# Low rows of k moved by GpSimd's own DMAs in the first two groups of a convolutional attention kernel

## Chip, cores and metric

The kernel runs on the 8 cores of one Trainium2 chip. Each core takes one image of the batch and runs the same program; no core waits for another. The time is the device time of one execution in microseconds (us), which is that of the slowest core, and the number that counts is the median of several runs.

## The reference, cut to what matters

For one image (64 rows, 128 columns, 32 channels) the kernel computes a normalised convolutional attention, row by row, and then a scan over the columns:

```python
x = x + _L0_conv_ref(_gn(x), Wq, bq, Wk, bk, Wv, bv)
#   q, k, v = dilated 3x3 convolutions of _gn(x)
#   scores  = jnp.einsum('bhqf,bhkf->bhqk', q, k)     one 128x128 matrix per row h
#   attn    = jax.nn.softmax(scores, axis=-1)
#   out     = jnp.einsum('bhqk,bhkf->bhqf', attn, v)
x = x + _L1_conv_ref(_gn(x), w, b)
#   for each column from the right: g = relu(conv_col(column + g) + b)
```

## The kernel before, in words

Wide products are made of halves: a value is kept as a high part in half precision and a low part, the rest that the high part leaves. The 64 rows are done in 8 groups of 8 rows. For group g, with buffers chosen by g:

- TensorE convolves q and k into one PSUM bank (`conv_qk`, L943). Of the 128 partitions, 32 hold q and 32 hold k of one half of the group's rows, and the other 64 the same of the other half (index j = 0, 1).
- ScalarE evacuates the bank twice: `kk` (L468), the high part in half precision, and `qk` (L469), in float32. VectorE copies `kk` to `qq` (L787). GpSimd subtracts, `qkl = qk - qq` (L356, function `lo_qk`): the low parts of q and k.
- q and k of one row lie on different partitions, and a matmul wants its two operands on the same ones. SyncE therefore moves 32-partition blocks between partitions with DMAs of 32 KB (function `move`): first two of `kk` (L276), for `scores`; then, once `qkl` is there, for each j one `qq <- qkl` (L279, low rows of q) and one `kl <- qkl` (L280, low rows of k). The four of L279 and L280 count up one semaphore, `lo_moved[s]`.
- TensorE makes `scores` (L968), of which VectorE takes the row maximum (L799), and then `shifted_scores`: eight matmuls with `kk` and `qq` over 64 partitions (L1001), which need the two `qq <- qkl` moves; eight with `kl` (L1006), which need the two `kl <- qkl` moves; and eight that subtract the maximum (L1011). Ahead of L1001 stands one wait for `lo_moved[s]` to reach 64 a use, so for all four moves.
- ScalarE takes the exponentials `pt` and `ph` (L515, L516), VectorE their difference `pl` (L805). TensorE convolves v (`conv_v`, L911), multiplies it in (`values`, L911 into `ps_o`), and VectorE divides and adds (L766 to L780).

The order on every engine is written by hand, and each engine runs its list in order. On TensorE, group 0 goes: `conv_qk(2)` with `scores(0)` inside it, `conv_v(1)`, `shifted_scores(0)`; then group 1: `scores(1)`, `conv_qk(3)`, `shifted_scores(1)`, `conv_v(2)`, `values(0)`; and so on. On SyncE, `move(0)`, `move(1)`, `move(2)` follow each other without anything between. On GpSimd, `lo_qk(0)`, `lo_qk(1)` and `lo_qk(2)` follow each other, then `lo_qk(3)`. After the groups come the second normalisation and the scan over 128 columns, which takes the second half of the time.

Of the kernel before, what the change touches and what calls it, by code (L numbers as in the profile page):

```python
# [33 lines left out]
B, H, W, C = 1, 64, 128, 32  # L34
# [33 lines left out]
def build(nc, x_rows, x_taps, w_conv, w_scan, bias_row, out):  # L68
    with ExitStack() as ctx:
        def sb(name, shape, dt=F32):  # L70
            return ctx.enter_context(nc.sbuf_tensor(name, shape, dt))
# [4 lines left out]
        def sem(name):  # L76
            return ctx.enter_context(nc.semaphore(name))
# [24 lines left out]
        qkl = [sb(f"qkl{s}", [P, TP * W], F16) for s in range(4)]  # L102
        kl = [sb(f"kl{s}", [P, TP * W], F16) for s in range(4)]
# [117 lines left out]

        xn_done = sem("xn_done"); hi_done = sem("hi_done"); lo_done = sem("lo_done")
        qk_mm = sem("qk_mm"); v_mm = sem("v_mm"); kk_done = sem("kk_done"); qk_done = sem("qk_done"); factors = sem("factors"); qk_factors = sem("qk_factors"); qkl_done = sem("qkl_done"); qk_scales = sem("qk_scales")
        qq_done = sem("qq_done"); k_moved = [sem(f"k_moved{s}") for s in range(4)]; lo_moved = [sem(f"lo_moved{s}") for s in range(4)]
        v_done = sem("v_done"); s_mm = sem("s_mm"); max_done = sem("max_done"); shifted = sem("shifted")
        exp_done = sem("exp_done"); exp_first = sem("exp_first"); pl_done = sem("pl_done"); pl_pool = sem("pl_pool"); shifted_first = sem("shifted_first"); vh_done = sem("vh_done"); pv_mm = sem("pv_mm"); recip = sem("recip"); norm_done = sem("norm_done")
        t_mm = sem("t_mm"); resid = sem("resid"); bn2 = sem("bn2")
# [12 lines left out]
        def over_groups(eng, step):  # L240

            for g in range(NG):
                step(g, g % 4, g // 4)
# [10 lines left out]
        def exists(g):  # L254
            return not isinstance(g, int) or g < NG

        @block.sync
        def _(sp):
            def load(g):
                sp.dma_start(raw[:, g].rearrange("p t w -> p (t w)"), x_taps[g]).then_inc(raw_in[g], 16)  # L260

            for q, cols in enumerate(pieces):
                piece = x_rows[P * cols.start:P * cols.stop].rearrange("(p w) -> p w", p=P)
                sp.dma_start(xo[:, cols], piece).then_inc(x_in[q], 16)
            sp.dma_start(wtb[:], w_conv).then_inc(w_in, 16)
            for g in range(NG):
                load(g)

            def move(g, s):
                q = [slice(2 * C * j, 2 * C * j + C) for j in range(2)]
                k = [slice(2 * C * j + C, 2 * C * (j + 1)) for j in range(2)]
                sp.wait_ge(qq_done, g + 1)
                for j in range(2):
                    sp.dma_start(kk[s][q[j]], kk[s][k[j]]).then_inc(k_moved[s], 16)  # L276
                sp.wait_ge(qkl_done, g + 1)
                for j in range(2):
                    sp.dma_start(qq[s][k[j]], qkl[s][q[j]]).then_inc(lo_moved[s], 16)  # L279
                    sp.dma_start(kl[s][q[j]], qkl[s][k[j]]).then_inc(lo_moved[s], 16)  # L280


            sp.dma_start(wb[:].rearrange("p d f -> p (d f)"), w_scan).then_inc(wl_in, 16)
            sp.wait_ge(zeroed, 1)
            for row in (64, 96):
                sp.dma_start(b_row[row:row + 1, :], bias_row).then_inc(wl_in, 16)
            move(0, 0)
            move(1, 1)

            def step(g, s, quarter):  # L290
                if exists(g + 2):
                    move(g + 2, (s + 2) % 4)

            over_groups(sp, step)

            for chunk in range(NCH):
                if chunk < NCH - 1:

                    sp.wait_ge(out_done, chunk + 1)
                else:  # L300

                    sp.wait_ge(last_out, SETS)
                sp.dma_start(out[chunk], og[:, chunk % 2]).then_inc(stored[chunk % 2], 16)
            for s in range(2):

                sp.wait_ge(stored[s], 16 * (NCH // 2))

        @block.gpsimd
        def _(pool):
# [42 lines left out]
            def lo_qk(g, s):  # L352

                pool.wait_ge(qq_done, g + 1)
                pool.wait_ge(qk_done, g + 1)
                nc.gpsimd.tensor_tensor(qkl[s][:], qk[s % 2][:], qq[s][:], ALU.subtract).then_inc(qkl_done, 1)  # L356

            for g in range(2):
                lo_qk(g, g)
# [25 lines left out]
            def step(g, s, quarter):  # L385
                if exists(g + 2):
                    lo_qk(g + 2, (s + 2) % 4)
                if g == 1:
                    split_scan_weights()
# [518 lines left out]
        def _(pe):  # L908
# [64 lines left out]

            def shifted_scores(g, s, quarter):

                pe.wait_ge(lo_moved[s], quarter * 64 + 64)
                if not isinstance(g, int) or g >= 1:
                    pe.wait_ge(exp_done, g)
                else:
                    pe.wait_ge(qk_done, 2)  # L980
                if g == NG - 1:
                    pe.wait_ge(max_done, g + 1)
                    for j, done in enumerate((shifted_first, shifted)):
                        both, rows = slice(2 * C * j, 2 * C * (j + 1)), slice(2 * C * j, 2 * C * j + C)
                        for tp in range(TP):
                            cols = slice(W * tp, W * tp + W)
                            nc.tensor.matmul(ps_t[:, j, tp, :], kk[s][both, cols], qq[s][both, cols],
                                             start=(tp == 0), stop=False, skip_group_check=True)
                        for tp in range(TP):
                            cols = slice(W * tp, W * tp + W)  # L990
                            nc.tensor.matmul(ps_t[:, j, tp, :], kl[s][rows, cols], qq[s][rows, cols],
                                             start=False, stop=False, skip_group_check=True)
                        for tp in range(TP):
                            last = nc.tensor.matmul(ps_t[:, j, tp, :], nmax[s % 2][:, j, tp:tp + 1].to_broadcast([P, P]), identb[:],
                                                    start=False, stop=(tp == TP - 1), skip_group_check=True)
                        last.then_inc(done, 1)
                    return
                for tp in range(TP):
                    for j in range(2):
                        both, cols = slice(2 * C * j, 2 * C * (j + 1)), slice(W * tp, W * tp + W)  # L1000
                        nc.tensor.matmul(ps_t[:, j, tp, :], kk[s][both, cols], qq[s][both, cols],  # L1001
                                         start=(tp == 0), stop=False, skip_group_check=True)
                for tp in range(TP):
                    for j in range(2):
                        rows, cols = slice(2 * C * j, 2 * C * j + C), slice(W * tp, W * tp + W)
                        nc.tensor.matmul(ps_t[:, j, tp, :], kl[s][rows, cols], qq[s][rows, cols],  # L1006
                                         start=False, stop=False, skip_group_check=True)
                pe.wait_ge(max_done, g + 1)
                for j in range(2):
                    for tp in range(TP):  # L1010
                        last = nc.tensor.matmul(ps_t[:, j, tp, :], nmax[s % 2][:, j, tp:tp + 1].to_broadcast([P, P]), identb[:],  # L1011
                                                start=False, stop=(tp == TP - 1), skip_group_check=True)
                last.then_inc(shifted, 1)
# [53 lines left out]
            def step(g, s, quarter):  # L1067
                s2 = s % 2
                if g >= NG - 2:
                    return  # L1070
                if g == 0:
                    conv_qk(2, 2, lambda: scores(0, 0, 0))
                    conv_v(1, 1)
                    shifted_scores(0, 0, 0)
                    return
                scores(g, s, quarter)
                if exists(g + 2):
                    conv_qk(g + 2, (s + 2) % 4)
                if not isinstance(g, int) or g >= 2:
                    to_rows(g - 2, s2)  # L1080
                shifted_scores(g, s, quarter)
                if g == NG - 3:
                    scores(g + 1, (s + 1) % 4, (g + 1) // 4)
                conv_v(g + 1, (s + 1) % 4)
                if not isinstance(g, int) or g >= 1:
                    values(g - 1, 1 - s2)

            over_groups(pe, step)
            shifted_scores(NG - 2, (NG - 2) % 4, (NG - 2) // 4)
            scores(NG - 1, (NG - 1) % 4, (NG - 1) // 4)  # L1090
            to_rows(NG - 4, 0)
# [162 lines left out]
```

## Time and profile before

| | us |
|---|---|
| median of 3 runs | 140.97 (140.73 to 141.1) |
| the profiled execution | 141.2 |
| its span on the slowest core, core 1 | 139.4 |
| spans of the other seven cores | 137.7 to 138.7 |
| attention groups on core 1, from the first `conv_qk` to the last `values` | about 15 to 66 |
| scan on core 1 | about 70 to 139 |

The profile follows one execution. The span runs from the first to the last instruction of a core; 1.8 us of the execution lie outside it. Times in rows are microseconds from the start of the span, and L with a number is the line of the kernel. PE is TensorE, PEld its weight load, DVE VectorE, ACT ScalarE, POOL GpSimd; SPq is SyncE's issue of a DMA. What stands in brackets at the end of a row is the idle time of the engine just before, and what ended it.

### The profile page before, as it was taken

The numbers are of one execution on the slowest core, as the hardware profiler recorded it, in microseconds if no ns is written. First come the engines' busy times: TensorE is split into PE (matmuls) and PEld (weight loads), VectorE is DVE, ScalarE is ACT, GpSimd is POOL, SyncE is SP. The second block draws the span as 40 slices with busy tenths as digits, with TensorE's granted clock in tenths as the row PEclk, the third lists the DMA queues.
The fourth block names the chain that finished last, engine by engine and source line by source line (L and its number), as shares of the span: only waits on it lengthen the run. The fifth ranks groups of instructions, "written<-read, shape, count | busy, mean of one in ns | idle before, by whom it ended". The sixth has DMA issues, their size and how long they took to land.

```text
span 139.4 us, 4526 instructions; the slowest of 8 cores (137.7 to 139.4 us)
## 1 busy us (share of the span) xinstructions
PE 119.7 (86%) x1833; PEld 83.4 (60%) x1833; DVE 101.5 (73%) x407; ACT 90.2 (65%) x166; POOL 35.3 (25%) x67
## 2 busy tenths in 40 slices
PE   4718999799999999984149999999999999999981
PEld 1113254556758767863147868677776868777660
DVE  6767916686998988969676777777777777777762
ACT  4007768799999759674079979795876859442000
POOL 6910424304823113260012031312112221300200
PEclk9999999999999999999555555555555555555555
DMA  4999201111111111100000001010101010010101
GB/s 138 156 298 328 108 0 52 47 56 43 38 35 49 40 51 32 42 0 0 5 0 0 7 0 44 0 39 5 39 5 39 2 36 10 5 39 5 39 0 39
DMA packets 5640, 6.51 MB, mean 47 GB/s; under 512 B 1138, under 2 KB 4084, under 8 KB 5620
## 3 DMA queue, kind: packets, MB, share of 16 engines
q1 hardware_dynamic: 5620, 6.23, 15.4%
q8 instruction: 14, 0.23, 0.8%
q14 instruction: 6, 0.05, 0.1%
HBM read 3.57 MB, written 1.08 MB: 33 GB/s over the span
## 4 chain that ended last, share of the span: by engine, by line
PE 65%; DVE 9%; ACT 8%; DMA 7%; issue 6%; SPq 2%; POOL 1%; ACTq 0%; DVEq 0%; POOLq 0%
PE ps_s L1157 8%; PE ps_t L1157 8%; PE ps_qk L943 7%; DMA xo<-x_rows 5%; PE ps_v L1157 4%; PE ps_o L1157 4%; PE ps_qk L1157 4%; PE ps_x L1157 4%; PE ps_v L911 3%; PE ps_t L1110 2%; ACT ph L516 2%; PE ps_s L1110 2%; PE ps_o L911 2%; DMA kl<-qkl 2%; PE ps_s L923 2%
## 5 line engine op out<-in xcount | busy, mean ns | idle before, releaser
L356 POOL TENSOR_TENSOR qkl<-qk,qq 128x512 f16<-128x512 f32 x8 | 9.3, 1160 | 25.4 <-ACT qk L469 17.4
L563 ACT ACTIVATE res<-xo,wtb 64x128 f32<-64x128 f32 x16 | 8.2, 510 | 5.7 <-POOL og L416 5.5
L799 DVE TENSOR_REDUCE nmax<-ps_s 128x8 bf16<-128x1024 f32 x8 | 9.7, 1215 | 0.8 <-PE ps_s L968 0.7
L535 ACT ACTIVATE xlh<-xo,bi,sc 64x128 f16<-64x128 f32 x15 | 9.1, 606 | 1.6 <-DVE bi L860 1.3
L409 POOL TENSOR_TENSOR xll<-xl,xlh 128x136 f16<-128x136 f32 x8 | 3.5, 441 | 25.5 <-ACT xl L535 25.5
L535 ACT ACTIVATE xl<-xo,bi,sc 64x128 f32<-64x128 f32 x16 | 9.6, 602 | 0.2
L482 ACT ACTIVATE gst<-gst,eps 128x1 f32<-128x1 f32 x2 | 0.6, 296 | 13.6 <-DVE gst L624 13.6
L923 PE MATMUL ps_s<-xl 128*128 128x512 f16 x16 | 7.6, 630 | 2.1 <-DVE xl L647 2.1
L805 DVE TENSOR_TENSOR pl<-pt,ph 128x1024 f16<-128x1024 f32 (+1 forms) x8 | 8.8, 1094 | 0.7 <-ACT ph L516 0.6
L515 ACT ACTIVATE pt<-ps_t,s_scale 128x1024 f32<-128x1024 f32 x7 | 7.9, 1128 | 2.1 <-PE ps_t L1011 2.0
L416 POOL TENSOR_TENSOR og<-og,res 128x264 f32<-128x264 f32 x7 | 5.2, 740 | 13.7 <-ACT og L574 13.6
L468 ACT ACTIVATE kk<-ps_qk,bqk,scales 128x512 f16<-128x512 f32 x7 | 5.5, 786 | 4.8 <-PE ps_qk L943 4.4
L911 PE MATMUL ps_v<-wh,xh 128*128 128x64 f16 x96 | 8.1, 193 | 0.4 <-DVE vl L774 0.4
L752 DVE TENSOR_TENSOR xl<-xn,xh 128x512 f16<-128x512 f32 x8 | 6.3, 793 | 2.6 <-ACT xh L458 2.6
L911 PE MATMUL ps_v<-wh,xl 128*128 128x64 f16 x96 | 8.0, 193 | 0.0
L911 PE MATMUL ps_v<-wlo,xh 128*128 128x64 f16 x96 | 8.0, 193 | 0.0
L516 ACT ACTIVATE ph<-ps_t,s_scale 128x1024 f16<-128x1024 f32 x7 | 7.9, 1126 | 0.0
L404 POOL TENSOR_TENSOR xrl<-xr,xrh 128x128 f16<-128x128 f32 x7 | 2.9, 421 | 17.6 <-ACT xr L535 17.6
L943 PE MATMUL ps_qk<-xh,wh 128*128 128x512 f16 x21 | 6.4, 416 | 0.0
L943 PE MATMUL ps_qk<-xh,wlo 128*128 128x512 f16 x21 | 6.3, 415 | 0.0
L917 PE MATMUL ps_x<-parts,same 128*128 128x60 f32 (+1 forms) x4 | 1.3, 418 | 5.7 <-DVE parts L617 5.7
L911 PEld LDWEIGHTS ps_v<-wh,xh 128*128 128x128 f16 x96 | 5.1, 98 | 1.3 <-DVE vl L774 0.7
(287 smaller groups left out, 433.1 us busy)
## 6 DMA issues: line engine op xcount, KB each, us to landing
raw<-x_taps SPq DMA_DIRECT2D x8, 256.0 KB, 8.3
out<-og SPq DMA_DIRECT2D x8, 132.0 KB, 1.8
xo<-x_rows SPq DMA_DIRECT2D x3, 256.0 KB, 3.0
kk<-kk SPq DMA_DIRECT2D x16, 32.0 KB, 1.9
qq<-qkl SPq DMA_DIRECT2D x16, 32.0 KB, 1.9
kl<-qkl SPq DMA_DIRECT2D x16, 32.0 KB, 1.9
wtb<-w_conv SPq DMA_DIRECT2D x1, 289.0 KB, 7.2
xo<-x_rows SPq DMA_DIRECT2D x2, 128.0 KB, 6.3
```

What stands on the lines that cost most here:

```text
L356: nc.gpsimd.tensor_tensor(qkl[s][:], qk[s % 2][:], qq[s][:], ALU.subtract).then_inc(qkl_done, 1)
L515: nc.scalar.activation(pt[s2][:], ps_t[:], ACT.Exp, scale=s_scale[:])
L516: nc.scalar.activation(ph[s2][:], ps_t[:], ACT.Exp, scale=s_scale[:]).then_inc(exp_done, 1)
L535: return nc.scalar.activation(to, columns(frm, chunk, odd), ACT.Identity, bias=bi2[frm, 0:1], scale=sc2[frm, 0:1])
L563: nc.scalar.activation(late[to, :, t0:t0 + COLS], columns(frm, chunk, 1), ACT.Identity, bias=bv[frm])
L752: nc.vector.tensor_tensor(xl[s][:, :, DIL:DIL + W], xn[:, s % 2], xh[s][:, :, DIL:DIL + W], ALU.subtract).then_inc(lo_done, 1)
L799: nc.vector.tensor_reduce(nmax[s][:], ps_s[:], AX_X, ALU.max, negate=True).then_inc(max_done, 1)
L805: nc.vector.tensor_tensor(pl[s][:, halves], pt[s][:, halves], ph[s][:, halves], ALU.subtract).then_inc(pl_done, 1)
L911: last = nc.tensor.matmul(out_ap, lhsT, rhs, start=(n == 0), stop=(n == len(pairs) - 1))
L923: nc.tensor.matmul(ps_s[:, 0].rearrange("p t w -> p (t w)"), xl[3][:, 0, 0:P], xl[3][:, :, 0:W], start=True, stop=True)
L943: last = nc.tensor.matmul(conv_bank(g), w_[:, d, for_qk], x_[s][:, :, DIL * d:DIL * d + W], start=(w_ is wh and x_ is xh and d == 0), stop ...
L1157: mm = nc.tensor.matmul(acc(n), w_[:, d, :], state[:, d:d + width], start=False, stop=last and d == 1, skip_group_check=True)
```

## The change

In groups 0 and 1 the two `kl <- qkl` moves leave SyncE's list. GpSimd issues them itself, on its own queue, right after its subtraction, and first waits for that subtraction to be done. They count up a semaphore of their own, `kl_first[s]`. On TensorE the wait ahead of L1001 asks for 32 less in the buffers 0 and 1, so for the two `qq <- qkl` moves alone, and a new wait for `kl_first[s]` stands between the matmuls with `kk` and those with `kl` in these two groups. Groups 2 to 7 are moved as before.

```diff
             for j in range(2):
                 sp.dma_start(qq[s][k[j]], qkl[s][q[j]]).then_inc(lo_moved[s], 16)
-                sp.dma_start(kl[s][q[j]], qkl[s][k[j]]).then_inc(lo_moved[s], 16)
+                if g >= 2:
+                    sp.dma_start(kl[s][q[j]], qkl[s][k[j]]).then_inc(lo_moved[s], 16)
...
             nc.gpsimd.tensor_tensor(qkl[s][:], qk[s % 2][:], qq[s][:], ALU.subtract).then_inc(qkl_done, 1)
+            if g < 2:
+                pool.wait_ge(qkl_done, g + 1)
+                for j in range(2):
+                    pool.dma_start(kl[s][2 * C * j:2 * C * j + C], qkl[s][2 * C * j + C:2 * C * (j + 1)]).then_inc(kl_first[s], 16)
...
-        pe.wait_ge(lo_moved[s], quarter * 64 + 64)
+        pe.wait_ge(lo_moved[s], quarter * 64 + (64 if s >= 2 else 32))
...
+        if g < 2:
+            pe.wait_ge(kl_first[s], 32)
         for tp in range(TP):
```

SyncE's list of moves for groups 0 and 1, before (the digit after a tile is its buffer, here the group):

```order
L279 DMA qq0<-qkl0 32x512 [waits qkl_done]
L280 DMA kl0<-qkl0 32x512
L279 DMA qq0<-qkl0 32x512
L280 DMA kl0<-qkl0 32x512
L276 DMA kk1<-kk1 32x512 [waits qq_done]
L276 DMA kk1<-kk1 32x512
L279 DMA qq1<-qkl1 32x512 [waits qkl_done]
```

and now:

```order
L279 DMA qq0<-qkl0 32x512 [waits qkl_done]
L279 DMA qq0<-qkl0 32x512
L276 DMA kk1<-kk1 32x512 [waits qq_done]
L276 DMA kk1<-kk1 32x512
L279 DMA qq1<-qkl1 32x512 [waits qkl_done]
```

The second `qq0` move comes one place earlier, and the moves of group 1 two places earlier.

GpSimd's list at the same place, after the change (before, the three L357 rows, there L356, stood behind each other):

```order
L357 TENSOR_TENSOR qkl0<-qk0,qq0 128x512 [waits qk_done,qq_done]
L361 DMA kl0<-qkl0 32x512 [waits qkl_done]
L361 DMA kl0<-qkl0 32x512
L357 TENSOR_TENSOR qkl1<-qk1,qq1 128x512 [waits qk_done,qq_done]
L361 DMA kl1<-qkl1 32x512 [waits qkl_done]
L361 DMA kl1<-qkl1 32x512
L357 TENSOR_TENSOR qkl2<-qk0,qq2 128x512 [waits qk_done,qq_done]
```

Two DMAs now stand ahead of the subtraction of group 1, and two more ahead of that of group 2.

TensorE's list at `shifted_scores(0)`, after the change:

```order
L1006 MATMUL ps_t<-qq0,kk0 128x128 [waits qk_done,lo_moved0]
L1006 MATMUL ps_t<-qq0,kk0 128x128 x7
L1013 MATMUL ps_t<-qq0,kl0 128x128 [waits kl_first0]
L1013 MATMUL ps_t<-qq0,kl0 128x128 x7
L1018 MATMUL ps_t<-identb,nmax0 128x128 [waits max_done]
```

The wait for `kl0` has moved behind the first eight matmuls; lines from here on are 5 or 7 higher than before.

## Rows read from the trace of the kernel before

**Rows 1.** The page's head, and TensorE's busy tenths in 40 slices.
```profile
span 139.4 us, 4526 instructions; the slowest of 8 cores (137.7 to 139.4 us)
PE   4718999799999999984149999999999999999981
```

**Rows 2.** Cores: span and granted TensorE clock of the two slowest.
```profile
core 1: 139.4 us, clock 0.736
core 5: 138.7 us, clock 0.737
```

**Rows 3.** Chain of waits in order of time: start, duration, what.
```profile
20.21 1.17 POOL qkl L356
23.19 2.67 DMA kl<-qkl
```

**Rows 4.** Timeline of SyncE's issues, core 1: start, duration, what.
```profile
21.39 0.51 SPq L279 DMA_DIRECT2D qq<-qkl  x1
21.94 0.58 SPq L280 DMA_DIRECT2D kl<-qkl  x1
23.81 1.73 SPq L276 DMA_DIRECT2D kk<-kk  x2
```

**Rows 5.** Timeline of TensorE, core 1.
```profile
24.86 0.25 PE L911 MATMUL ps_v<-wh,xl 128*128 128x64 f16 x3
25.91 0.40 PE L1001 MATMUL ps_t<-qq,kk 64*128 64x128 f16 x8 [0.80 <-DMA kl<-qkl]
26.24 0.40 PE L1006 MATMUL ps_t<-qq,kl 32*128 32x128 f16 x8
26.57 0.62 PE L1011 MATMUL ps_t<-identb,nmax 128*128 128x128 bf16 x8
29.82 0.40 PE L1006 MATMUL ps_t<-qq,kl 32*128 32x128 f16 x8
31.00 0.26 PE L911 MATMUL ps_v<-wh,xh 128*128 128x64 f16 x3 [0.22 <-DVE vl L774]
35.34 0.40 PE L1001 MATMUL ps_t<-qq,kk 64*128 64x128 f16 x8
```

**Rows 6.** Timeline of ScalarE, core 1: the first exponential.
```profile
27.22 1.12 ACT L515 ACTIVATE pt<-ps_t,s_scale 128x1024 f32<-128x1024 f32 x1 [0.83 <-PE ps_t L1011]
```

**Rows 7.** Stretches: length, busy PE, PEld, DVE, ACT, POOL, PEclk, DMA share, GB/s.
```profile
27.20:37.40 10.20, 9.82 (x166) 6.37 (x166) 8.01 (x12) 10.15 (x14) 3.99 (x6) 1.00 0.17 50
36.77:51.90 15.13, 15.12 (x285) 10.84 (x285) 14.01 (x26) 12.60 (x19) 4.50 (x5) 1.00 0.15 42
```

**Rows 8.** Landing of `kl` moves issued at 21.94, then at 23.19, core 1.
```profile
DMA to landing us min/median/max: 1.9/1.9/1.9
...
DMA to landing us min/median/max: 2.7/2.7/2.7
```

**Rows 9.** DMA queues, core 1, 23.25 to 23.50: packets, MB, share of 16 engines.
```profile
q8 instruction: 1, 0.02, 27.9%
```

**Rows 10.** Core 0: queues of 22.25 to 22.50, landing of `kl` issued at 22.07, TensorE.
```profile
q8 instruction: 1, 0.02, 36.0%
...
DMA to landing us min/median/max: 3.0/3.0/3.0
...
25.16 0.40 PE L1001 MATMUL ps_t<-qq,kk 64*128 64x128 f16 x8 [1.20 <-DMA kl<-qkl]
```

**Rows 11.** Timeline of GpSimd, core 1.
```profile
23.18 1.16 POOL L356 TENSOR_TENSOR qkl<-qk,qq 128x512 f16<-128x512 f32 x1 [1.81 <-ACT qk L469]
25.73 1.16 POOL L356 TENSOR_TENSOR qkl<-qk,qq 128x512 f16<-128x512 f32 x1 [1.40 <-ACT qk L469]
34.25 0.29 POOL L372 TENSOR_SCALAR cst_w<-b_row 1x128 f16<-1x128 f32 x1 [0.19 <-POOL qkl L356]
```

**Rows 12.** Timeline of VectorE, core 1.
```profile
21.45 0.69 DVE L752 TENSOR_TENSOR xl<-xn,xh 128x512 f16<-128x512 f32 x1 [1.74 <-ACT xh L458]
26.14 1.29 DVE L752 TENSOR_TENSOR xl<-xn,xh 128x512 f16<-128x512 f32 x1 [0.90 <-ACT xh L458]
```

More of the change, by code:

```diff
@@ L223, in build @@
         qk_mm = sem("qk_mm"); v_mm = sem("v_mm"); kk_done = sem("kk_done"); qk_done = sem("qk_done"); factors = sem("factors"); qk_factors = sem("qk_factors"); qkl_done = sem("qkl_done"); qk_scales = sem("qk_scales")
-        qq_done = sem("qq_done"); k_moved = [sem(f"k_moved{s}") for s in range(4)]; lo_moved = [sem(f"lo_moved{s}") for s in range(4)]
+        qq_done = sem("qq_done"); k_moved = [sem(f"k_moved{s}") for s in range(4)]; lo_moved = [sem(f"lo_moved{s}") for s in range(4)]; kl_first = [sem(f"kl_first{s}") for s in range(2)]
         v_done = sem("v_done"); s_mm = sem("s_mm"); max_done = sem("max_done"); shifted = sem("shifted")
```

## The prediction, made before the change was run

> **What bounds the kernel now.** I read the page first: the span is 139.4 us on core 1 and TensorE is nearly always busy: its slices of 3.49 us dip at the start, to 7 tenths in the one from 24.4 to 27.9, and from 59 to 73 us [rows 1]. Core 1 is the slowest by 0.7 us [rows 2], so I argue on it. Next I read the chain of waits in order of time around the first group. It goes from GpSimd's subtraction (1.17 us) over SyncE's four move issues to one DMA, the second `kl <- qkl` of group 0, 2.67 us from issue to landing [rows 3]. The reader is to see that a DMA stands in the chain only here and at the loads.
>
> The timelines show the price of it. `conv_v(1)` begins its last three matmuls at 24.86 and ends at 25.11; L1001 starts at 25.91, after 0.80 us of idle TensorE put down to that `kl` move; then come L1006 at 26.24 and L1011 at 26.57 [rows 5]. So eight matmuls in a row cost about 0.33 us. ScalarE waited 0.83 us for L1011 and takes the first exponential at 27.22 [rows 6]. From there ScalarE is busy 10.15 of 10.20 us up to 37.4, and then TensorE 15.12 of 15.13 us up to 51.9 [rows 7]: two full engines in turn. Whatever the first exponential gains or loses is handed on to the end. No more than 0.80 us can be gained here, because before 25.11 TensorE has other work.
>
> Why did that move take 2.67 us? The `kl` move issued at 21.94 landed in 1.9 us, the one issued at 23.19 in 2.7 [rows 8]. Just after the later issue a single packet of a queue of kind "instruction" starts, of 0.02 MB, which fills 27.9% of 16 engines times 0.25 us, so 1.12 us of one DMA engine [rows 9]. On core 0 that packet takes 36.0%, so 1.44 us, the move lands in 3.0 us and TensorE idles 1.20 us [rows 10]. A longer packet, a later landing. SyncE's two issues that follow take 1.73 us instead of about 1.2 [rows 4]. I read this as one DMA engine that holds its share of every move until the instruction packet is through.
>
> **The change, part by part.** SyncE loses four issues of about 0.58 us. The second `qq0` move takes the place of the first `kl0` move, so it is issued at 21.94 [rows 4] and lands 1.9 us later, at 23.84 [rows 8]. L1001 then waits for nothing that is later than TensorE itself and starts at 25.11, 0.80 earlier. The `kk1` moves go out near 22.75 instead of 23.81, so even if the instruction packet holds them as it held the `kl` move (2.67 us), the second (issued near 23.35) lands at about 26.0; `scores(1)` wants it at 26.3 at the earliest. No cost there.
>
> GpSimd gets, for group 0, one wait and two DMAs. The wait for its own subtraction costs what such a wait costs later on GpSimd, 0.19 us [rows 11]; the subtraction ends at 21.38 [rows 3], so the first DMA starts at 21.57. No row of before shows a DMA issued by GpSimd. I bound d, the time that one holds GpSimd, by SyncE's issue, 0.51 us [rows 4], and by twice that subtraction, 2.3 us; I take 1.0 us, nearest to GpSimd's pass over 128x512, 1.16 us [rows 11], as its list is software of the same engine. After the issue I add what SyncE's move needs, 1.9 - 0.58 = 1.32 us, to land. The second `kl0` move is then issued at 22.57, leaves GpSimd at 23.57 and would land at 24.89. But the instruction packet starts in the window from 23.25 to 23.50 [rows 9] and it belongs to the program's position, which nothing ahead of it moves. The DMA leaves GpSimd behind it, so one of its 16 shares is held as the old move's was, and it lands when that one did, at 23.19 + 2.67 = 25.86.
>
> The Trainium skill ("DMA: Bandwidth & Descriptors", section "Issuing engines are not separate DMA queues") says that DMAs of SyncE, ScalarE and GpSimd all run on the same 16 engines and that a second issuer saves issue time only. By that rule a queue of GpSimd's own does not pass the held engine, which is the sum here; with engines of its own the move would land at 24.89 and the sum would be rival A. No run shown so far has a GpSimd DMA to test it on.
>
> Sum for the held case: L1001 runs from 25.11 to 25.44 under the wait; L1006 starts at 25.91 instead of 26.24: **0.33 us gained**. The order of shares behind the packet may put the landing up to 0.2 us to either side, so 0.13 to 0.53.
>
> Group 1: the next subtraction started at 23.18 [rows 11]; now it waits for two DMAs, to 21.57 + 2.0 = 23.57, ends at 24.73, and with 0.19, two DMAs of 1.0 and 1.32 its second `kl1` lands at 28.24. TensorE wants it for L1006 at 29.82 [rows 5] less the gain, near 29.5: covered, with 1.2 us to spare. Without that cover each microsecond is paid by `conv_v(2)`, which has 0.22 us of slack [rows 5]. In general this landing is 24.24 + 4d. The subtraction of group 2 moves from 25.73 to 26.9; its moves are wanted by TensorE for L1001 at 35.34 [rows 5] and are issued by a SyncE that has less to do. Cost nothing.
>
> The profiled execution of 141.2 us becomes 140.87; it lies 0.23 above the median, so for the median I forecast **140.64**.
>
> **The rivals.** *A, fully hidden.* GpSimd's moves pass ahead of the instruction packet or are not held by it. For: 24.89 is well before the 25.44 at which L1006 would want it. Against: the packet starts near 23.4 and the second DMA leaves GpSimd about then. It gives the whole 0.80: 140.17. Up to d = 1.27 an unheld move is in time (21.57 + 2d + 1.32 = 25.43).
>
> *B, GpSimd becomes the bound: slower.* If one DMA holds GpSimd for long, the landing of `kl1` at 24.24 + 4d passes 29.82 + 0.22 = 30.04, from d = 1.45 on; TensorE then waits in `shifted_scores(1)` with `conv_v(2)`, `values(0)` and everything else queued behind. At d = 1.75 the landing is 31.24, 1.2 us late, less some 0.2 that ScalarE's lead absorbs: 1.0 us lost, 141.97. For: four factors of d. Against: it needs an issue 2.5 times as long as SyncE's.
>
> *C, a wait in place of the wait.* VectorE and GpSimd hold each other up: the same VectorE subtraction took 0.69 us at 21.45 and 1.29 at 26.14, beside GpSimd's pass from 25.73 to 26.89 [rows 11, 12]. If GpSimd's two DMAs hold it likewise for 2.0 us, `xl` ends at 24.1, the copy to `qq1` behind it slips by about 2 us and `scores(1)` gets its `kk1` moves near 27.2, as late as today; or VectorE comes first and the moves land 0.7 later, near the old time. Either way nothing is left: 140.97. So it is too if the gain is swallowed by any other wait of the first two groups.
>
> The Trainium skill ("SBUF — State Buffer", section "SBUF: two separate sides") says that a VectorE operation with two SBUF inputs shuts out only a GpSimd operation that reads SBUF, and that one in a two-port mode keeps GpSimd from writing descriptors. The row at 26.14 agrees with the first half (GpSimd's pass reads); by it the DMAs would be held by the short copy alone, which makes C less likely.
>
> **How the numbers follow.** Held case 0.40, A 0.25, B 0.22, C 0.13. A measurement tells 0.3%, 0.42 us, from no change. Faster: nearly all of A (0.25) and a quarter of the held case (0.10), 0.35. Same: the rest of the held case (0.30), C less a little (0.11), together 0.41. Slower: B and the little of C, 0.24. The forecast itself sits inside the "same" band. The range reaches down to A, 140.17 less 0.07 of scatter, 140.1, and up to 141.8, short of B's 141.97, leaving out about half of B and little else. The held case alone is 140.4 to 140.9.
>
> **What would show it.** Two GpSimd issues after each of the first two subtractions, with their duration d; L1001 at 25.11 with no idle; a wait of about 0.5 us ahead of the matmuls with `kl`; the first exponential near 26.9; the instruction packet still near 23.4. If that wait is gone, A; if group 1's matmuls with `kl` wait, B; if VectorE's `xl` near 21.5 is long, C. I am wrong altogether if the DMAs hold GpSimd for over 1.45 us or if the gain at 27 us is not there at 70.

## The result, and the profile after

The changed kernel takes 140.03 us in the median of 6 runs (139.6 to 140.44), the kernel before 140.86 (140.33 to 141.1): a ratio of 0.9934, 95% interval 0.9911 to 0.9956. It is 0.8 us faster, where the prediction had 140.64 and a range from 140.1.

Each run also gives the span of every core. Their mean over eight cores and all runs scatters less than the slowest core, so the experiments below are compared by it too. In a few runs the cores of one die took longer at a lower granted clock; ratios and mean spans leave these runs out, medians do not.

The page of the changed kernel (slowest core now core 6): head, TensorE's busy tenths in 40 slices, and the queue that is new.
```profile
span 138.5 us, 4526 instructions; the slowest of 8 cores (136.5 to 138.5 us)
PE   4718999999999999984339999999999999999992
...
q0 software_dynamic: 128, 0.13, 0.3%
```

The slice that stood at 7 tenths in [rows 1] is at 9 tenths: the hole in TensorE's work at the first group is gone or small. Which of the two, the timeline of core 6 around `shifted_scores(0)` tells (start, duration, what, idle time before; L1006, L1013 and L1018 are the L1001, L1006 and L1011 of before, L520 is L515).
```profile
21.54 1.14 SPq L279 DMA_DIRECT2D qq<-qkl  x2
21.60 0.69 DVE L757 TENSOR_TENSOR xl<-xn,xh 128x512 f16<-128x512 f32 x1 [1.74 <-ACT xh L463]
21.83 1.21 POOL L361 DMA_DIRECT2D kl<-qkl  x2 [0.31 <-POOL qkl L357]
22.86 1.98 SPq L276 DMA_DIRECT2D kk<-kk  x2
23.32 1.15 POOL L357 TENSOR_TENSOR qkl<-qk,qq 128x512 f16<-128x512 f32 x1 [0.28 <-ACT qk L474]
25.53 0.40 PE L1006 MATMUL ps_t<-qq,kk 64*128 64x128 f16 x8 [0.28 <-DMA qq<-qkl]
25.86 0.40 PE L1013 MATMUL ps_t<-qq,kl 32*128 32x128 f16 x8
26.85 1.11 ACT L520 ACTIVATE pt<-ps_t,s_scale 128x1024 f32<-128x1024 f32 x1 [0.32 <-PE ps_t L1018]
```

On this core TensorE still waits 0.28 us, now for a `qq` move. On core 0 the wait is the one that the prediction expected:
```profile
23.49 0.40 PE L1006 MATMUL ps_t<-qq,kk 64*128 64x128 f16 x8
24.75 0.40 PE L1013 MATMUL ps_t<-qq,kl 32*128 32x128 f16 x8 [0.86 <-DMA kl<-qkl]
```

GpSimd's two issues take 1.21 us together. Over both groups (durations in ns: min/median/max; then the landing of the four) they are cheap to issue and not always quick to land:
```profile
L361 POOL DMA_DIRECT2D kl<-qkl x4: 498/509/712, 21.8 to 25.3; - x4
...
DMA to landing us min/median/max: 1.7/1.8/3.1
```

To compare kernels I count from the start of the first subtraction on each core (L356, now L357), since the loads ahead of it end at different times on different cores. The first exponential then starts at 7.17 us before and 6.63 after, the scan's first step at 50.59 and 50.01, the span ends at 119.09 and 118.09 (means of the eight cores of the two profiled runs). So 0.54 us comes in at the first group and is carried, undiminished, to the scan. Another 0.4 us comes in behind that, in a place that the change doesn't touch.

That place is SyncE's last instructions. Its wait for the last store, the branch behind it and its last semaphore, before (ns of one, then start of the first and the last):
```profile
L306 SPq EVENT_SEMAPHORE  x1: 17/17/17, 138.6 to 138.6; - x1
...
L69 SPq COMPARE_BRANCH  x1: 33/33/33, 139.0 to 139.0; - x1
...
L69 SPq EVENT_SEMAPHORE  x1: 17/17/17, 139.3 to 139.3; - x1
```
and after:
```profile
L307 SPq EVENT_SEMAPHORE  x1: 17/17/17, 138.0 to 138.0; - x1
...
L69 SPq COMPARE_BRANCH  x1: 33/33/33, 138.1 to 138.1; - x1
...
L69 SPq EVENT_SEMAPHORE  x1: 17/17/17, 138.4 to 138.4; - x1
```

Before, 0.46 us pass between the landed store and the branch, on all eight cores; after, 0.06, on all eight. Nothing is waited for there that a row names. The records of that stretch on core 1 (136.77 to 139.05) hold packets of the store's queue alone:
```profile
q1 hardware_dynamic: 144, 0.14, 17.4%
```

### The profile page after: what moved, and what is told of

It is laid out like the page before. It is cut to its first block, busy times and chain, and to the rows that moved or that the text cites. A ratio compares the mean times of both kernels' runs of the same rounds, so it can differ in the third digit from the quotient of the medians.

```text
span 138.5 us, 4526 instructions; the slowest of 8 cores (136.5 to 138.5 us)
## 1 busy us (share of the span) xinstructions
PE 120.9 (87%) x1833; PEld 83.6 (60%) x1833; DVE 101.5 (73%) x407; ACT 89.9 (65%) x166; POOL 37.6 (27%) x71
## 4 chain that ended last, share of the span: by engine, by line
PE 68%; DVE 9%; ACT 8%; DMA 7%; issue 5%; SPq 1%; POOL 1%; ACTq 0%; DVEq 0%; POOLq 0%
PE ps_s L1164 8%; PE ps_t L1164 8%; PE ps_qk L948 7%; PE ps_o L1164 5%; PE ps_v L1164 5%; PE ps_qk L1164 5%; PE ps_x L1164 4%; DMA xo<-x_rows 4%; PE ps_v L916 3%; DMA qq<-qkl 2%; PE ps_t L1117 2%; ACT ph L521 2%; PE ps_o L916 2%; PE ps_s L1117 2%; PE ps_s L928 2%
## 5 line engine op out<-in xcount | busy, mean ns | idle before, releaser
L357 POOL TENSOR_TENSOR qkl<-qk,qq 128x512 f16<-128x512 f32 x8 | 9.3, 1160 | 22.3 <-ACT qk L474 14.0
L520 ACT ACTIVATE pt<-ps_t,s_scale 128x1024 f32<-128x1024 f32 x7 | 7.9, 1123 | 1.6 <-PE ps_t L1018 1.5
L948 PE MATMUL ps_qk<-xl,wh 128*128 128x512 f16 x21 | 6.1, 401 | 0.0
```

Of the source, the lines that this page charges most:

```text
L520: nc.scalar.activation(pt[s2][:], ps_t[:], ACT.Exp, scale=s_scale[:])
L948: last = nc.tensor.matmul(conv_bank(g), w_[:, d, for_qk], x_[s][:, :, DIL * d:DIL * d + W], start=(w_ is wh and x_ is xh and d == 0), stop ...
```

## Theories and experiments

My theory after the result: the gain is two things, some 0.45 us at the first group, where the split wait and the earlier `qq` move let TensorE start sooner behind a packet that still holds the moves, and 0.4 us at the end, where SyncE stalls once at a fixed place in its program, which four instructions fewer move out of the way. The rivals: GpSimd's queue is what brings the first part; the end hangs on GpSimd's queue being in use, or on chance; and the packet has no part in it.

All runs in one table. The fourth column is the mean span over cores and runs against that of the kernel before on the same chip, with the standard error; the last is the start of the first exponential after the first subtraction (before: 7.17).

| run | median us | ratio, 95% interval | mean span, us | first exponential |
|---|---|---|---|---|
| sync_padded | 140.51 | 0.9973 (0.9952 to 0.9994) | -0.45 ± 0.06 | 6.92 |
| sync_longer_before | 140.14 | 0.9960 (0.9931 to 0.9988) | -0.37 ± 0.07 | 7.16 |
| split_wait | 140.86 | 1.0000 (0.9973 to 1.0026) | -0.16 ± 0.06 | 6.91 |
| sync_reordered | 140.25 | 0.9958 (0.9927 to 0.9988) | -0.38 ± 0.07 | 6.86 |
| gpsimd_one_wait | 140.05 | 0.9955 (0.9927 to 0.9983) | -0.60 ± 0.06 | 6.80 |
| gpsimd_group0 | 139.97 | 0.9932 (0.9905 to 0.9959) | -0.61 ± 0.05 | 6.89 |
| changed_again | 140.39 | 0.9945 (0.9913 to 0.9976) | -0.79 ± 0.07 | 6.69 |
| sync_reordered_longer | 139.94 | 0.9937 (0.9903 to 0.9970) | -0.69 ± 0.07 | 6.75 |
| packet_early_before | 140.72 | 1.0005 (0.9980 to 1.0031) | -0.39 ± 0.08 | 6.23 |
| packet_clear_before | 142.09 | 1.0093 (1.0057 to 1.0129) | +0.55 ± 0.18 | 6.23 |
| packet_clear_after | 139.36 | 0.9902 (0.9863 to 0.9941) | -1.44 ± 0.08 | 6.14 |
| reordered_packet_clear | 142.36 | 1.0107 (1.0058 to 1.0155) | +0.61 ± 0.09 | 6.14 |

The last column is from one profiled run each, and two runs with the same program up to there (sync_padded, changed_again) differ by 0.23, so differences of 0.2 in it say little by themselves.

### The end of SyncE's program

**sync_padded**: the changed kernel, longer again by what it had lost. Two of these waits make one instruction: the trace has 79 records of SyncE before, 75 in the changed kernel and 79 here.
```diff
             over_groups(sp, step)
+            for _ in range(8):
+                sp.wait_ge(qkl_done, 1)
```


> The changed kernel with eight waits on SyncE that are long met (ahead of the store loop), four instructions, so that its program is as long as that of before. Theory (the 0.4 us at the end hang on the length of SyncE's program): the stretch from the last store's issue to the end of the span is 2.6 us again on every core, time 140.45. Rival (they come from GpSimd's own queue being in use, or chance): it stays at 2.2, time 140.05. The first exponential is at 6.63 after the first subtraction's start by both.

Measured: the 0.4 us are back. Store landed, branch, on its slowest core:
```profile
L309 SPq EVENT_SEMAPHORE  x1: 17/17/17, 137.3 to 137.3; - x1
...
L69 SPq COMPARE_BRANCH  x1: 38/38/38, 137.8 to 137.8; - x1
```
The gap is 0.47 us on all eight cores, the mean span 0.34 ± 0.10 us longer than the changed kernel's (-0.45 against -0.79 in changed_again, each against the kernel before on its own chip), and GpSimd's queue is in use as in the changed kernel. The rival falls.

**sync_longer_before**: the kernel before, made longer still; the same edit with `range(16)`.

> The kernel before with sixteen long-met waits more on SyncE ahead of its store loop (eight instructions more than before, twelve more than the changed kernel); nothing else. Theory (SyncE stalls once for some 0.4 us at a fixed place in its program, wherever that comes in time): the place now comes among the stores, where SyncE waits for og anyway, so the 0.46 us ahead of its last branch is gone and the stretch from the last store's issue to the end is 2.2 us, as in the changed kernel, though the program is longer; mean span over the cores 0.4 us under before's, time 140.45. Rival (the more instructions, the longer the end): 2.6 us or more, time 140.9 or more.

Measured:
```profile
L308 SPq EVENT_SEMAPHORE  x1: 17/17/17, 138.3 to 138.3; - x1
...
L69 SPq COMPARE_BRANCH  x1: 38/38/38, 138.4 to 138.4; - x1
```
Eight instructions more and the gap is gone (0.06 us, as in the changed kernel), the mean span 0.37 us shorter and the kernel faster, with the first exponential where it was (7.16). So it is not the length but the place: SyncE stalls for some 0.4 us at one position of its program, and it costs only where nothing else is being waited for. Counted in SyncE's records, that position is just ahead of the 77th wherever the stall shows: the branch before and in sync_padded (the 77th of 79), the last semaphore in gpsimd_group0 below (the 77th of 77). The changed kernel has no 77th, and here it is the issue of a store, which comes after 5.9 us of waiting anyway. What SyncE does in that time no row shows.

### The first group

**split_wait**: the wait alone; all moves are SyncE's, in the old order.
```diff
-                    if g >= 2:
-                        sp.dma_start(kl[s][q[j]], qkl[s][k[j]]).then_inc(lo_moved[s], 16)
+                    sp.dma_start(kl[s][q[j]], qkl[s][k[j]]).then_inc(kl_first[s] if g < 2 else lo_moved[s], 16)
...
-                if g < 2:
-                    pool.wait_ge(qkl_done, g + 1)
-                    for j in range(2):
-                        pool.dma_start(kl[s][2 * C * j:2 * C * j + C], qkl[s][2 * C * j + C:2 * C * (j + 1)]).then_inc(kl_first[s], 16)
```


> SyncE issues all moves in the order of before; only the wait of shifted_scores is split, so the kk matmuls of groups 0 and 1 wait for the two qq moves and the kl matmuls for the two kl moves. Theory (the split wait is the gain, the queue is not): the first exponential comes 0.3 us earlier after the start of the first subtraction than in before (7.17 us, mean of the eight cores), to about 6.85, because the kl matmuls still wait for the fourth move. Rival (GpSimd's own issue is the gain): no more than 0.1. The last store's issue to the end of the span stays at 2.6 us, as SyncE's program is as long as before. Time about 140.55 by the theory, 140.8 by the rival, before at 140.86.

Measured: 0.16 us in the mean span, 0.26 at the first exponential, nothing in the time of the slowest core. That is less than the 0.3 expected, because the third move, a `qq`, is held as well as the fourth: on all eight cores L1001 waits for it. Core 0:
```profile
24.46 0.40 PE L1001 MATMUL ps_t<-qq,kk 64*128 64x128 f16 x8 [0.58 <-DMA qq<-qkl]
```

**sync_reordered**: as split_wait, but SyncE issues `qq`, `qq`, `kl`, `kl` (the new lines alone; GpSimd's lines are gone as there).
```diff
+                    if g >= 2:
+                        sp.dma_start(kl[s][q[j]], qkl[s][k[j]]).then_inc(lo_moved[s], 16)
+                if g < 2:
+                    for j in range(2):
+                        sp.dma_start(kl[s][q[j]], qkl[s][k[j]]).then_inc(kl_first[s], 16)
```


> SyncE alone moves everything, in groups 0 and 1 in the order qq, qq, kl, kl, with the split wait; GpSimd issues nothing. It tells the order from the queue. Theory (the last kl is issued at the same time as before, so the packet holds it as before): first exponential 0.3 us earlier than before's 7.17 after the first subtraction's start, no more than with the split wait alone; mean span over the cores 0.2 us under before's, end at 2.6 us. Rival (getting qq out early is what counts, whoever issues): 0.5 earlier, mean span 0.45 under before's, as with GpSimd's queue.

Measured: 0.38 us in the mean span, near the rival's 0.45 and twice what I expected. That is 0.22 ± 0.09 more than split_wait, on another chip; the first exponential of the one profiled run is only 0.05 earlier than there. The rows show how the order can count: with `qq` issued ahead of the packet, L1001 starts without a wait on six of the eight cores, so the eight matmuls go under the wait for `kl`.

**gpsimd_one_wait**: the changed kernel with the wait for `kl_first` ahead of all sixteen matmuls.
```diff
                 pe.wait_ge(lo_moved[s], quarter * 64 + (64 if s >= 2 else 32))
+                if g < 2:
+                    pe.wait_ge(kl_first[s], 32)
...
-                if g < 2:
-                    pe.wait_ge(kl_first[s], 32)
                 for tp in range(TP):
```


> The changed kernel, but the kk matmuls of groups 0 and 1 wait for GpSimd's kl moves too, ahead of all sixteen. Theory: the last of the four moves sets the start and all sixteen matmuls follow it, so the first exponential is 0.3 us later than in the changed kernel's forms (6.6 to 6.9 after the first subtraction), about 7.1, nearly as before; what is left of the gain is the end (2.2 us), mean span 0.45 us under before's, time 140.5. Rival (the split is worth nothing once GpSimd issues, since qq comes last): first exponential 6.7, mean span 0.85 under before's, time 140.1.

Measured: 0.60 us, between the theory's 0.45 and the rival's 0.85. Of it 0.4 are the end's, so 0.2 is left at the first group without the split. Against changed_again the split is worth another 0.19 ± 0.09, on two chips; in the last column, with its scatter, it does not show.

**gpsimd_group0**: GpSimd moves `kl` of group 0 only (the conditions `g < 2` become `g == 0`).

> GpSimd moves kl of group 0 alone, with the split wait there; group 1 is as before. Theory: all of the gain ahead of the scan is group 0's, so the first exponential is 0.5 us earlier than in before (6.6 us after the first subtraction's start) and stays so to the start of the scan. Of the end, SyncE now issues two DMAs fewer than before and two more than the changed kernel: if the stretch from the last store's issue to the end goes by steps with the length of SyncE's program, it is 2.2 or 2.6 us, nothing between. Time 140.35 (end at 2.6) or 139.95 (end at 2.2). Rival (group 1's moves matter too): the first exponential 0.5 earlier, the second 0.3 or less.

Measured: the first exponential at 6.89, where 6.6 was expected, and all later ones as much earlier (the second at 12.31, 12.59 before), so the rival falls. The mean span gains 0.61, and the end is neither 2.2 nor 2.6 us but 2.44. "Nothing between" was wrong: the stall now stands between SyncE's last two instructions, where 0.24 of it still counts (2.44 against 2.20). From the branch on:
```profile
L69 SPq COMPARE_BRANCH  x1: 33/33/33, 138.5 to 138.5; - x1
L69 SPq DRAIN  x1: 7/7/7, 138.7 to 138.7; - x1
L69 SPq EVENT_SEMAPHORE  x1: 17/17/17, 139.1 to 139.1; - x1
```
Less the 0.16 gained at the end, 0.45 is left, as much as with both groups (0.45 ± 0.06 in sync_padded): as far as the scatter tells, all of it comes from group 0, and in group 1 the moves had time to spare.

**changed_again** and **sync_reordered_longer** (sync_reordered with the sixteen waits of sync_longer_before), on one chip.

> The changed kernel, on the chip of this call. Theory: mean span 0.85 us under before's, 140.0 us, 2.2 us from the last store's issue to the end; first exponential between 6.6 and 6.9 after the first subtraction, and qq or kl as the move that TensorE waits for changes from core to core. Rival (the first comparison was a lucky one): 0.4 us under before's.

> SyncE alone moves everything, in the order qq, qq, kl, kl with the split wait, and has the sixteen waits more. GpSimd issues nothing. Theory: order and split give 0.4 us, the place of SyncE's stall another 0.4, so that the mean span is 0.8 us under before's and within 0.15 of the changed kernel's: nothing of the gain needed GpSimd's queue. Rival (GpSimd's queue is worth something of its own): 0.2 us or more behind the changed kernel. Time 140.05 by the theory.

Measured: -0.79 ± 0.07 with GpSimd's queue, -0.69 ± 0.07 without; with the end at 2.6 us in both it was -0.45 (sync_padded) and -0.38 (sync_reordered). GpSimd's own queue is worth 0.10 ± 0.09 us in this kernel by the pair on one chip: not told apart from nothing, and hardly more than 0.3. Order, split and the place of SyncE's stall bring the rest.

### The packet

**packet_early_before**: the kernel before, with tiny matmuls where TensorE is idle.
```diff
             keep_warm(WARM[0])
+            for _ in range(36):
+                nc.tensor.matmul(ps_s[0:16, 0, 0, 0:16], xl[3][:, 0, 0:16], xl[3][:, 0, 0:16], start=True, stop=True)
```


> The kernel before with 36 tiny matmuls (16x16) more behind the first keep_warm stretch, where TensorE is idle; their 72 instructions bring every instruction packet of TensorE's earlier in its program, the first of them to about 18.5 us, ahead of the moves of group 0. Theory (the packet holds the moves): the four moves land in 1.9 us each, the last at about 25.1 in the times of core 1, the first exponential comes about 0.75 us earlier than in before (6.4 us after the first subtraction's start), time about 140.1. Rival (the move is slow for its place in the queue): first exponential unchanged at 7.17, time 140.9.

Measured: the first part as expected and more. The first exponential comes 0.94 us earlier, on every core between 6.21 and 6.25, and L1001 has no idle time ahead of it. On core 1, where the first subtraction starts at 19.89, the queues from 19.20 to 19.60, the landing of the second `kl` move, then TensorE:
```profile
q8 instruction: 1, 0.02, 14.1%
...
DMA to landing us min/median/max: 1.9/1.9/1.9
...
24.79 0.40 PE L1001 MATMUL ps_t<-qq,kk 64*128 64x128 f16 x8
...
58.65 0.40 PE L987 MATMUL ps_t<-qq,kk 64*128 64x128 f16 x4 [0.49 <-DMA kl<-qkl]
```
The last row is where part of the gain went. A later packet, brought forward by the same 72 instructions, now falls on the moves of group 7, where TensorE waits 0.49 us for `kl`: the queues from 55.50 to 56.50, and the landing of the `kl` move issued there.
```profile
q8 instruction: 1, 0.02, 8.9%
...
kl<-qkl SPq DMA_DIRECT2D x1, 32.0 KB, 3.3
```
Of the 0.94 us, 0.56 reaches the scan's start. In the mean span 0.39 is left, in the slowest core's time nothing that can be measured; the rest of that loss I did not follow, and its cause stays open.

**packet_clear_before**: the same with `range(90)`.

> As with 36 tiny matmuls, but 90 of them (180 instructions, 2.65 us of TensorE time between 6.0 and 8.7 us, where it is idle): worked out from the instructions that stood ahead of each packet in before, the packets should then fall about 17 us ahead of the first subtraction and at 6, 14, 21, 27, 34.5 us behind it, none between 0 and 5 us nor between 35.6 us and the last kl move of group 7, where the 36 had put one (0.49 us of waiting for kl there). Theory: the 0.9 us that the first exponential gains is now kept to the start of the scan; mean span 0.9 us under before's, time 140.0. Rival (some later stage takes it whatever the packets do): mean span 0.4 under before's again, time 140.6.

Measured: wrong sign. The first packet is off the moves of group 0 (6.23), but the next one now starts 5.2 to 5.5 us behind the subtraction, and there it holds the second `kk` move of group 1. Core 3, the slowest: the queues from 24.40 to 24.70, the landing of that `kk` move, and the timeline:
```profile
q8 instruction: 1, 0.02, 28.8%
...
DMA to landing us min/median/max: 3.7/3.7/3.7
...
27.09 0.39 PE L968 MATMUL ps_s<-kk,qq 32*128 32x128 f16 x8 [1.78 <-DMA kk<-kk]
27.41 1.46 PE L943 MATMUL ps_qk<-xh,wh 128*128 128x512 f16 x3
...
34.29 0.82 PE L943 MATMUL ps_qk<-xh,wh 128*128 128x512 f16 x3
```
and the stretch behind it (columns as in [rows 7]):
```profile
28.00:32.00 4.00, 4.00 (x30) 1.60 (x28) 2.81 (x4) 2.29 (x5) 0.00 (x0) 0.65 0.18 54
```
TensorE idles 1.78 us and then runs the next convolution at a granted clock of 0.65 instead of 1.00, so partly at 1.2 GHz: three matmuls in 1.46 us where later ones take 0.82. On five of the eight cores the clock fell like this (0.57 to 0.71 in the same stretch, behind waits of 1.22 to 1.78 us); on the other three it stayed at 1.00 behind waits of 1.22 to 1.26, and core 6, one of them, took 137.4 us instead of 140.6. In reordered_packet_clear below a core kept 1.00 behind a wait of 1.93 us, so the length of the wait alone does not tell which. I had looked for the packet among group 1's `qq` and `kl` moves, which had time to spare, and not at its `kk`.

**packet_clear_after** and **reordered_packet_clear**: the same 90 matmuls in the changed kernel, and in sync_reordered.

> The same 90 tiny matmuls in the changed kernel. Theory: without a packet on the moves the first exponential is at 6.2 after the first subtraction with GpSimd's queue as well as without, and the end stays at 2.2 us; mean span 1.3 us under before's, time 139.6: the fastest. What GpSimd's queue is worth without the packet is the difference to the other 90-matmul run less the 0.4 of the end: 0 by the theory, 0.2 or more if the queue is worth something by itself.

> SyncE alone, reordered, split wait, with the 90 tiny matmuls. The packet then falls at 5.3 us after the first subtraction, where SyncE's second kk move of group 1 is under way (issued at 4.2 with SyncE's four lo moves ahead of it, at 3.05 with GpSimd's two). Theory: the scores of group 1 wait for it as in the run of the kernel before with 90 matmuls, TensorE idles over 1 us and its clock falls on some cores; mean span 0.3 us or more over before's, time 141.5 or more, 2 us over GpSimd's form with the same 90: here the second queue is what counts. Rival (the split wait or the order saves it): time 139.8.

Measured: 139.36 us, the fastest kernel of this case, against 142.36. Core 3 with GpSimd's queue:
```profile
21.68 1.12 SPq L276 DMA_DIRECT2D kk<-kk  x2
...
25.21 0.40 PE L973 MATMUL ps_s<-kk,qq 32*128 32x128 f16 x8
```
and with SyncE alone:
```profile
22.89 1.20 SPq L276 DMA_DIRECT2D kk<-kk  x2
...
27.22 0.60 PE L972 MATMUL ps_s<-kk,qq 32*128 32x128 f16 x8 [1.81 <-DMA kk<-kk]
```
Two `kl` issues fewer on SyncE send the `kk` moves of group 1 out 1.1 us earlier (the first 2.51 us after the subtraction's start against 3.59), so that the second lands at 4.94, ahead of the packet at 5.3, instead of at 7.87. Here `kl` on GpSimd's queue is worth 2.05 us in the mean span, of which 0.4 are the end's; in the program without the tiny matmuls it was about 0.1. Whether SyncE alone would reach the same with group 1's `kk` moves ahead of group 0's `kl` moves, no run shows. At group 0 it is worth nothing once the packet is away: the first exponential is at 6.14 in both.

## Why the prediction was wrong

**The step that failed** is "Whatever the first exponential gains or loses is handed on to the end", together with costing SyncE's four issues by their durations alone. What is handed on is right: 0.54 at the first exponential, 0.58 at the scan's start. But the end itself was taken as given, and the four issues were also four instructions. Their absence moved SyncE's stall off the path, for 0.40 us at the end of the profiled spans, about half of the whole gain. sync_padded and sync_longer_before show it: 0.34 ± 0.10 and 0.37 ± 0.07 in the mean span. The gap was there to be read in the profile of before: 0.46 us from SyncE's last wait to its branch, with nothing waited for; that four instructions fewer would remove it was not. With that term the sum would have been 140.24. Of the 0.2 still missing, 0.12 is the size of the held case, below, and 0.11 that the kernel before has a median of 140.86 in six runs, not the 140.97 of three; this is within the scatter.

**The held case** had the right cause, a packet that holds the moves of GpSimd's queue as it held SyncE's, but not the right way to it. In the sum the second `kl` move leaves GpSimd behind the packet's start, because d was taken as 1.0 us. In the run it leaves 2.7 us after the subtraction's start, ahead of the packet on every core (3.0 to 3.9), and is held all the same. On core 0 it leaves GpSimd at 21.36; the packet and the landing of the move (queues from 22.00 to 22.25):
```profile
q8 instruction: 1, 0.02, 39.9%
...
DMA to landing us min/median/max: 3.9/3.9/3.9
```
So a move that is already under way is held too. By the prediction's own terms (up to d = 1.27 an unheld move is in time) a move that left so early would have given rival A; that the held case came was in this respect luck. Its mean was mis-sized: 0.33 forecast, 0.45 ± 0.06 measured (sync_padded, where the end is as before), inside the 0.13 to 0.53. That core 0 gains 0.34, nearly the eight matmuls' 0.33, is chance: in changed_again core 0 waits for `qq` instead. Of the other cores that wait for `kl`, the move came 0.4 and 0.6 us ahead of the old one on cores 1 and 5, and 0.2 behind it on core 2.

The Trainium skill ("DMA: Bandwidth & Descriptors", section "Issuing engines are not separate DMA queues") says that all issuers share the same engines and save issue time only. The runs agree: the moves of the second queue were held by the same packet, and what it saved, where it counted, was the 1.1 us that two issues take of SyncE's time.

**d** was taken as 1.0 us and is 0.50 to 0.71, at the lower bound, SyncE's issue. GpSimd's wait for its own subtraction is 0.3 us, not 0.19. The next subtraction is not delayed: on core 6 it starts at 23.32, when ScalarE's `qk` is there.

**"L1001 starts at 25.11 with no idle"** holds on cores 0, 1, 2 and 5. On the other four it waits 0.20 to 0.59 us for the second `qq` move, which I had land in 1.9 us, ahead of the packet's hold. The packet reached it too. On those four cores the packet starts 3.01 to 3.06 us after the subtraction's start, while that move is under way, and the move lands at 5.05 to 5.45; on the other four the packet starts at 3.19 to 3.94 and the move lands at 3.62 to 3.64. The profiled runs of changed_again and sync_padded part in the same way: held at starts from 2.97 to 3.13, not held from 3.31 on. So one or two tenths of a microsecond in the packet's start, which differs from core to core and from run to run, decide which move TensorE waits for; this is much of the scatter in the first exponential.

**Rival A** did not come: TensorE still waits for `kl` or `qq` on every core, though on core 1 by only 0.1 us, and that core's first exponential gains 0.75, nearly the 0.80 of A. **Rival B** needed d over 1.45. **Rival C** needed VectorE's `xl` to be long beside GpSimd's DMAs; it took 0.69 us at 21.60, as in [rows 12].

**The packet as the cause** was argued from two cores and is now shown: moved away, it leaves L1001 without idle time, and moved onto other transfers it makes those late (L987 of group 7, L968 of group 1). The Trainium skill ("Runtime: NRT & Kernel Launch", section "Instruction fetch mechanics") says that an engine's sequencer fetches its program ahead in blocks of 16 KiB over a DMA queue of its own and that this is mostly hidden. The rows agree in the size, 0.02 MB a packet [rows 9]. Hidden it was not here, since it fell on moves that TensorE waits for.

**The chances**: "faster" had 0.35. It needed the upper part of the held case or A; the term at the end decided it.

## What to carry to other kernels

Read the last microseconds of the slowest core as closely as the rest: a gap ahead of an engine's last branch in which nothing is waited for can lie on the path (here 0.46 us, of which 0.34 to 0.40 came back), and a few instructions more or fewer on that engine may move it. When a small transfer is late, look for an instruction packet beside it; it moves with the instruction count ahead of it, so any edit can shift one onto or off a critical move, and a gain at one place may be such a shift. Here it paid, by 0.2 to 0.4 us, to split a wait for several transfers by what needs them and to issue the transfer needed first ahead of the others; a second issuing engine helps where the first one's issues delay something that is wanted.

## What the runs showed that I had not expected

SyncE stalls once, for some 0.4 us, at a place fixed in its program: ahead of the last branch before, between its last two instructions with two DMAs fewer, not seen in the span with four fewer, and hidden with eight instructions more. A DMA of 32 KB holds GpSimd for 0.50 to 0.71 us and lands in 1.7 to 1.9 us when nothing holds it, in up to 3.9 us (core 0) when the packet does, though the packet's own share at that place is 0.9 to 1.6 us of one engine; why the hold outlasts it is open. Ninety tiny matmuls ahead of the work, on an idle engine, changed the mean span by -0.65 us in the changed kernel (-1.44 against -0.79) and by +0.55 in the kernel before.
